# A four-layer graph network: where small weights are loaded, semaphores cleared, a table stored and the output finished

## What was changed

Twelve column vectors of 2 KB (two of them in halves of larger tiles), the bias `b1c` and the three small MLP weights are loaded by SyncE at the start of the first stage, ahead of the record store; `cols_in` and `late_in` are waited for where they are first needed. `Wo` and `bor` go into the room of the key table `tk3` and are loaded during the weighted sums of layer 0. `renew` clears each run of neighbouring semaphores with one instruction. The key/value table is stored during the block of the query product `q2`. In layer 3 `x + beta` is formed at the start of the logits stage, and the end is one block, `finish`, which multiplies by gamma, adds and stores node block by node block.

```diff
...
             ln_scalar(a, e, s, src, dst, func)
-def node_linear(e, name, srcs, dstT, gb, funcT, lin, evac, ln=None, needs=(), before=None):
+def node_linear(e, name, srcs, dstT, gb, funcT, lin, evac, ln=None, needs=(), before=None, sync=None):
...
     G = KC // 4
     R = 4
     with nc.Block() as block:
+        if sync:
+            @block.sync
+            def _(sp):
+                sync(sp)
+
         @block.vector
         def _(v):
             if ln:
...
         @block.sync
         def _(sp):
+            for sem, tile, src in e.early:
+                sp.dma_start(tile, src, allow_slow_non_contiguous=True).then_inc(sem, 16)
             sp.wait_ge(ph_ready, 1)
             sp.dma_start(e.rec.rearrange("(p j) f -> p (j f)", p=P), e.phantom.rearrange("p j f -> p (j f)")).then_inc(filled, 16)
             sp.wait_ge(filled, 16)
...
         e = self.e
         ln_scalar(a, e, self.ln, e.h, e.t0, ACT.Identity)
+        a.wait_ge(e.cols_in, 16 * 4)
+
         def turn(b):
             a.wait_ge(self.turned, b + 1)
             for c in range(4):
...
                 st.settle()
                 st(v.tensor_tensor(e.fac[:, :, :], e.fac[:, :, :], e.fack[:, :, :], ALU.add))
                 st.settle()
+            v.wait_ge(e.late_in, 16 * 12)
             st(v.tensor_tensor(e.fac[:, :, :], e.fac[:, :, :], e.srt[:, :, F_W:F_W + 1].to_broadcast([P, NT, 8]), ALU.mult))
             st.settle()
             for c in range(6):
...
             @block.gpsimd
             def _(g):
                 gather_loop(g, e, name, e.srcI, table, e.gb0, msg, got.sems)
+
+            @block.sync
+            def _(sp):
+                for sem, tile, src in prefetch:
+                    sp.dma_start(tile, src).then_inc(sem, 16)
         else:
             @block.sync
             def _(sp):
...
             steps(v, [(2, statistics), (2, scales), (1, lower), (4, attributes_lower), (0, product)])
-def logits_l3(e):
+def logits_l3(e, out_in):
     H = 8
     nc = e.nc
     got = RingRows(e)
     stored = e.sem("a3_stored")
-    turned, rows, ready, added, leaked, dests = (
-        e.sem(f"a3_{f}") for f in ("turned", "rows", "ready", "added", "leaked", "dests"))
+    turned, rows, ready, added, leaked, dests, shifted = (
+        e.sem(f"a3_{f}") for f in ("turned", "rows", "ready", "added", "leaked", "dests", "shifted"))
     with nc.Block() as block:
         @block.gpsimd
         def _(g):
...
                                        op0=ALU.mult, op1=ALU.max).then_inc(leaked, 1)
                 hold(v, (leaked, it + 1), (turned, it))
                 v.tensor_tensor(e.lg[:, :, 0:H], e.lg3[:, :, :], e.fac[:, bass.ds(it * U, U), :], ALU.mult).then_inc(ready, 1)
+            v.wait_ge(out_in, 32)
+            for b in range(NB):
+                v.tensor_tensor(e.x[:, b, :], e.x[:, b, :], e.beta[:, :], ALU.add).then_inc(shifted, 1)
             ring_turns(v, turn)
+            v.wait_ge(shifted, NB)
         @block.tensor
         def _(pe):
...
             with nc.Block() as block:
                 @block.gpsimd
                 def _(g):
-                    for handle in sems.held:
-                        g.sem_clear(handle)
+                    numbers = sorted(handle.num for handle in sems.held)
+                    ends = [k for k in numbers if k + 1 not in numbers]
+                    for first, last in zip([k for k in numbers if k - 1 not in numbers], ends):
+                        g.sem_clear(range(first, last + 1))
             sems.scope.close()
             sems.held.clear()
...
         e.carry = sb("carry", [16, P + 1])
+        e.gnc, e.bnc, e.gqc, e.bqc = (sb(name, [P, 4]) for name in ("gnc", "bnc", "gqc", "bqc"))
+        e.gkvc, e.bkvc = sb("gkvc", [P, 8]), sb("bkvc", [P, 8])
         layer0 = ExitStack()
+        e.b1c = sb("b1c", [P, 16], F32, layer0)
+        e.Wm1 = sb("Wm1", [8, 64], F32, layer0)
+        e.Wm2 = sb("Wm2", [64, 64], F32, layer0)
+        e.Wm3 = sb("Wm3", [64, 64], F32, layer0)
         e.g1c, e.b1lc, e.g2c, e.b2lc = (sb(name, [P, 4], F32, layer0) for name in ("g1c", "b1lc", "g2c", "b2lc"))
         s1 = ExitStack()
-        e.tk3 = sb("tk3", [P, NB, 3, D], BF16, s1)
+        e.tk3f = sb("tk3", [P, NB * 3 * D // 2], F32, s1)
+        e.tk3 = e.tk3f[:, :].bitcast(BF16).rearrange("p (b k n) -> p b k n", b=NB, k=3)
         with ExitStack() as sc:
             e.phantom = e.srt
             e.nodeno = sb("nodeno", [P, NB * P], F32, sc)
...
             e.emb = sb("emb", [P, 8, 8], F32, sc)
             e.loads0 = [(e.emb.rearrange("p k h -> p (k h)"),
                          i["L3_gnn_et_emb"].rearrange("k (h a) -> a (k h)", a=1).to_broadcast([P, 64]))]
+            e.cols_in, e.late_in = e.sem("cols_in"), e.sem("late_in")
+            e.early = [(e.cols_in, e.g1c[:, :], column(i["L0_gnn_ln1_g"])), (e.cols_in, e.b1lc[:, :], column(i["L0_gnn_ln1_b"])),
+                       (e.cols_in, e.g2c[:, :], column(i["L0_gnn_ln2_g"])), (e.cols_in, e.b2lc[:, :], column(i["L0_gnn_ln2_b"])),
+                       (e.late_in, e.Wm1[:, :], i["L1_gnn_W_mlp1"]), (e.late_in, e.Wm2[:, :], i["L1_gnn_W_mlp2"]),
+                       (e.late_in, e.Wm3[:, :], i["L1_gnn_W_mlp3"]), (e.late_in, e.b1c[:, :], column(i["L0_gnn_b1"]))]
+            e.early += [(e.late_in, tile, column(i[f"L2_gnn_{w}"])) for tile, w in (
+                (e.gnc[:, :], "no_g"), (e.bnc[:, :], "no_be"), (e.gqc[:, :], "hq_g"), (e.bqc[:, :], "hq_be"),
+                (e.gkvc[:, 0:4], "hk_g"), (e.gkvc[:, 4:8], "hv_g"), (e.bkvc[:, 0:4], "hk_be"), (e.bkvc[:, 4:8], "hv_be"))]
             e.ROWS_AT = 41
             e.Wqkv_in = e.sem("Wqkv_in")
             with ExitStack() as s2:
...
                 e.tk_ = sb("tk_", [P, NB, D], F32, s2)
                 e.tout = sb("tout", [P, QueriesKeysValues.SLOTS, D], F32, s2)
                 e.rest = sb("rest", [P, NB, D], F32, s2)
-                load(e, "w0a", [(e.g1c[:, :], column(i["L0_gnn_ln1_g"])), (e.b1lc[:, :], column(i["L0_gnn_ln1_b"])),
-                                (e.g2c[:, :], column(i["L0_gnn_ln2_g"])), (e.b2lc[:, :], column(i["L0_gnn_ln2_b"]))],
+                load(e, "w0a", [],
                      [(e.Wqkv_in, e.Wqkv[:, :, :], rows(i["L0_gnn_Wqkv"])), (e.Wqkv_in, e.bqkv[:, :], line(i["L0_gnn_bqkv"]))])
                 node_ln(e, "n0", e.x, e.h, ACT.Relu)
                 scatter_records(e, QueriesKeysValues(e))
...
         renew()
         with layer0 as sc:
+            e.Wo = e.tk3f[:, 0:4 * D].rearrange("p (c n) -> p c n", c=4)
+            e.bor = e.tk3f[:, 4 * D:5 * D]
+            wo_in = e.sem("wo_in")
             with ExitStack() as s2:
-                e.Wm1 = sb("Wm1", [8, 64], F32, s2)
-                e.Wm2 = sb("Wm2", [64, 64], F32, s2)
-                e.Wm3 = sb("Wm3", [64, 64], F32, s2)
                 e.fin = sb("fin", [P, U, 8], F32, s2)
                 e.fT = sb("fT", [8, U * P], F32, s2)
                 e.hh1 = sb("hh1", [64, U * P], F32, s2)
                 e.hh2 = sb("hh2", [64, U * P], F32, s2)
                 e.h3 = sb("h3", [64, U * P], F32, s2)
-                load(e, "wm", [(e.Wm1[:, :], i["L1_gnn_W_mlp1"]), (e.Wm2[:, :], i["L1_gnn_W_mlp2"]),
-                               (e.Wm3[:, :], i["L1_gnn_W_mlp3"])])
                 edge_buffers(e, sb, s2)
                 logits_l0(e, RadialLayers(e))
                 segment_softmax(e, "s0", 8, False)
-                weighted_sums(e, "b0", 8, e.tv)
+                weighted_sums(e, "b0", 8, e.tv, [(wo_in, e.Wo[:, :, :], rows(i["L0_gnn_Wo"])), (wo_in, e.bor[:, :], spread(i["L0_gnn_bo"]))])
                 divide_sums(e, "d0", 8, "max")
-            s1.close()
             with ExitStack() as s2:
                 e.h1 = sb("h1", [P, NB, D], F32, s2)
-                e.Wo = sb("Wo", [P, 4, D], F32, s2)
-                e.bor = sb("bor", [P, D], F32, s2)
                 e.W1 = sb("W1", [P, 4, 4 * D], F32, s2)
-                e.b1c = sb("b1c", [P, 16], F32, s2)
                 e.W2 = sb("W2", [P, 16, D], F32, s2)
                 e.b2r = sb("b2r", [P, D], F32, s2)
                 e.uT = sb("uT", [P, 4, NB * P], F32, s2)
                 e.W1_in, e.W2_in = e.sem("W1_in"), e.sem("W2_in")
-                load(e, "w0b", [(e.Wo[:, :, :], rows(i["L0_gnn_Wo"])), (e.bor[:, :], spread(i["L0_gnn_bo"])),
-                                (e.b1c[:, :], column(i["L0_gnn_b1"]))],
+                load(e, "w0b", [],
                      [(e.W1_in, e.W1[:, :, :], rows(i["L0_gnn_W1"])), (e.W2_in, e.W2[:, :, :], rows(i["L0_gnn_W2"])),
                       (e.W2_in, e.b2r[:, :], spread(i["L0_gnn_b2"]))])
...
                         steps(v.tensor_tensor(e.h[:, b, :], e.h[:, b, :], e.bor[:, :], ALU.add))
                 node_linear(e, "wo", [e.t0], e.hT, None, ACT.Copy, [(e.Wo[:, :, :], None)],
                             lambda v, b, n, ps: v.tensor_tensor(e.h1[:, b, :], ps[:, :], e.h[:, b, :], ALU.add),
-                            before=h_and_bias)
```

(88 more changed lines are left out.)

## The program it belongs to

```python
h = relu(layernorm(x)); x = x + L0(h)   # q, k, v; logits q[src].k[dst]; softmax by dst; @ Wo; feed-forward
h = relu(layernorm(x)); x = x + L1(h)   # radial MLP of the edges (W_mlp1..4), products, sums by receiver
h = relu(layernorm(x)); x = x + L2(h)   # k, v = mlp([h[src], edge_attr]), q = mlp(h); softmax by dst; mlp
h = relu(layernorm(x)); x = x + L3(h)   # graph attention, then:
# L3: out = segment_sum(msg, dst) + h
#     return (out - mean) / sqrt(var + eps) * ln_gamma + ln_beta
```

## Where the time went without the edit

| | |
|---|---|
| time, median of 3 runs | 2558.46 us (2556.69 to 2561.3) |
| profiled execution, its own time | 2560.84 us |
| its span in the trace | 2559.1 us |
| TensorE busy | 1938.4 us (76%) |
| VectorE busy | 1392.4 us (54%) |
| GpSimd busy | 925.0 us (36%) |
| ScalarE busy | 793.2 us (31%) |
| mean granted TensorE clock | 0.868 of full speed |

### Profiler output for the unedited kernel

How to read it: one execution, slowest core, us unless ns; L and a number is a source line. 1 busy time by engine, 2 the same in 40 slices (tenths; PEclk the granted TensorE clock), 3 DMA queues, 4 the chain that set the end, 5 groups by cost and what they waited for, 6 DMA issues and landing times. The chain is left out here.

```text
span 2559.1 us, 35898 instructions
## 1 busy us (share of the span) xinstructions
PE 1938.4 (76%) x7586; PEld 1153.6 (45%) x7599; DVE 1392.4 (54%) x3308; ACT 793.2 (31%) x1894; POOL 925.0 (36%) x939
## 2 busy tenths in 40 slices
PE   5580069689499699994849999999997598545593
PEld 2230023245254344443428888888885354323251
DVE  5765467556200365881247777777775473221465
ACT  0210024300211100551137777777775000201000
POOL 0188055075000274640014444444442000057470
PEclk9795589889699899997979999999999799755797
DMA  1110456265490274753044444444441560110471
GB/s 52 56 44 7 100 174 181 55 192 163 160 351 1 92 224 135 207 148 132 0 146 130 141 142 142 141 141 141 142 138 66 198 224 1 33 25 7 125 205 52
DMA packets 158746, 308.14 MB, mean 120 GB/s; under 512 B 52201, under 2 KB 70136, under 8 KB 158037
## 3 DMA queue, kind: packets, MB, share of 16 engines
q0 software_dynamic: 65392, 195.72, 25.9%
q1 hardware_dynamic: 89836, 107.81, 13.1%
q10 hardware_dynamic: 3449, 3.81, 0.5%
HBM read 245.58 MB, written 61.60 MB: 120 GB/s over the span
## 5 line engine op out<-in xcount | busy, mean ns | idle before, releaser
L740 POOL DMA_INDIRECT gb<-d_ts,srcI x168 | 161.4, 961 | 347.4 <-ACTq L1220 253.1
L1035 PE MATMUL psum<-gb,oh 128*128 128x512 f32 x504 | 281.5, 649 | 0.0
L1552 ACT ACTIVATE units<-psum,bkvc,gkvc 128x128 f32<-128x128 f32 x632 | 229.5, 473 | 1.0 <-PE psum L1510 0.8
L740 POOL DMA_INDIRECT sg<-d_tes,srcI x84 | 79.5, 946 | 318.0 <-POOLq L222 292.7
L1012 DVE TENSOR_TENSOR gb<-gb,wt 128x512 f32<-128x512 f32 x252 | 172.5, 685 | 0.2 <-issue 0.2
L1457 POOL DMA_INDIRECT d_lgd<-lg,oslot x79 | 79.6, 1008 | 257.0 <-DVE lg L1608 252.4
L1324 PE MATMUL psum<-msgs,marks 128*128 128x512 f32 x336 | 169.1, 628 | 3.5 <-DVE msgs L1285 2.5
L1010 DVE TENSOR_SCALAR oh<-lane,dloc 128x128 f32<-128x128 f32 x252 | 73.9, 293 | 154.2 <-PE psum L1035 99.8
L1453 POOL DMA_INDIRECT gkv<-d_tkv,osrc x79 | 76.9, 973 | 217.7 <-POOLq L1395 185.9
L1032 PEld LDWEIGHTS psum<-wt,oh 128*128 128x128 f32 x504 | 93.4, 195 | 115.7 <-issue 114.7
L1241 ACT ACTIVATE msgs<-t,srt 128x128 f32<-128x128 f32 x252 | 78.2, 388 | 202.5 <-DVE t L1269 191.7
(11 more groups left out here) (324 smaller groups left out, 4300.8 us busy)
## 6 DMA issues: line engine op xcount, KB each, us to landing
d_vd<-zeros SPq DMA_DIRECT2D x7, 3072.0 KB, 24.2
gb<-d_vd SPq DMA_DIRECT2D x21, 1024.0 KB, 5.5
W<-in_L_gnn_W SPq DMA_DIRECT2D x2, 4096.0 KB, 19.5
spread<-d_dlocd SPq DMA_DIRECT2D x6, 896.0 KB, 6.0
h3r<-d_h3d SPq DMA_DIRECT2D x84, 64.0 KB, 3.4
ea<-in_edge_attr SPq DMA_DIRECT2D x78, 64.0 KB, 1.8
Wqkv<-in_L_gnn_Wqkv SPq DMA_DIRECT2D x1, 3072.0 KB
d_h3d<-h SPq DMA_DIRECT2D x21, 128.0 KB, 2.3
```

The source lines that it names most:

```text
L740: g.indirect_dma_start(buf[:, t % ring, :], None, table[:, :], bass.IndirectOffsetOnAxis(ap=index[:, t:t + 1], axis=0)).then_inc(got[t % r ...
L1035: pe.matmul(e.acc[:, bass.ds(blk * D, D)], e.oh[:, u, :], e.gb2[:, u, :], start=False, stop=True, skip_group_check=True).then_inc(used, 1)
L1552: i = a.activation(e.units[:, (4 * k + c) * P:(4 * k + c + 1) * P], e.ps[3 + k][:, c * P:(c + 1) * P], ACT.Relu, scale=e.gkvc[:, 4 * k + c ...
```

## Expected

Where the change acts, every engine stands behind a DMA, semaphore clears or one engine's chain. Savings 14 + 6 + 4.5 + 4.3 + 3 + 3.3 + 10.5 = 45.6 us, net 41.6, gave 2517 us, range 2505 to 2531.

## On the chip

Run time went down by 1.7%.

The changed kernel takes 2514.31 us (median of 4 runs, 2512.03 to 2516.09) where the kernel before takes 2559.0 us: 44.7 us less, a ratio of 0.9825 (95% interval 0.9808 to 0.9842). The profiled execution has a span of 2514.2 us at a mean granted TensorE clock of 0.872; before, 2559.1 us at 0.868. TensorE is busy 1940.6 us, VectorE 1392.1 us and ScalarE 793.3 us, as before within 3 us. So idle time went, not work.

The account below looks back on a forecast made before the run.

Parts of the forecast that it names:

- Clears: At four semaphore renewals SyncE waited 16.5 us for 241 single clears; a few range clears should leave about 2.5, saving 14.
- The key/value table stored behind the query product: In the 10.3 us store, this table is two thirds of 3.9 MB; behind the query product it hides, saving 6 us.
- Wo and its bias loaded early: Load block of Wo, W1 and W2: 1.3 MB less ahead of its last issue saves 4 to 5 us.
- the long last issue of that block: Load block of Wo, W1 and W2: its last issue alone stands 13.39 us for queue room and holds the block.
- Small loads moved to the start: Columns before `w2a` save 4.3 us, four in `w0a` 3, the `wm` block 3.3; loading at the very start costs 3.
- The end: After ScalarE's last work: earlier VectorE finish and partly hidden output store together give 10 to 11 us.
- VectorE's part: At the end, by block, two of three passes run behind ScalarE's 3.6 us, so VectorE ends some 6 us earlier.
- the store of the first four blocks: In the 13.9 us output store at the end, only these blocks' 4 us hide.
- One DMA engine for the last 113 rows: Final store: the last block, 226 KB at 26 GB/s on one of 16 engines, keeps about 8.7 us.
- The strongest way to the other side: Early columns delay the first stage 20 us and half-clock TensorE eats the rest: 2564 us; chance of slower 0.01.
- The net forecast of 41.6 us: Whole kernel: savings of 45.6 us, less 3 for early small loads and 1 for Wo among the gathers.

## Afterwards

### Why the prediction was right

The main cause of the gain of 44.7 us is that every part of the change takes time out of places where all engines stand still, so each part arrives at the end nearly in full. The largest is the clearing of semaphores: 241 single clears became five range clears, and SyncE's wait there fell from 16.5 to 2.3 us. The five parts, undone one by one, gave back 13.2 us (clears), 10.2 (the end), 10.4 (small loads), 3.9 (Wo) and 6.5 (key/value store), together 44.2 us. Each of these has an interval of 3.5 to 6 us to either side, so that they add up so closely is partly luck. What carries the account is that each part also shows in its own rows of the traces.

- **Clears, forecast 14 us, since every engine waits for GpSimd there.** SyncE's wait at the four renewals fell by 14.2 us; with single clears put back it was 16.7 us and the kernel took 13.2 us more. This is the largest part.
- **The key/value table stored behind the query product instead of after it, forecast 6 us.** The wait for the tables fell from 10.3 to 4.5 us, and putting the store back cost 6.5 us. The product did not get slower by it.
- **Wo and its bias loaded early, so that 1.3 MB less stand ahead of W1 and W2, forecast 4 to 5 us.** The load block ahead of the feed-forward went from 19.5 to 14.3 us. Wo and its bias, put back alone, lengthened it by 4.4 us; the 8 KB bias `b1c`, put back with the small loads, by 1.2, which the forecast did not count apart. The forecast took the long last issue of that block, 13.39 us, as the sign of what stands ahead. That issue hardly changed, to 13.29 us. The block got shorter ahead of it: the issues of W1 and W2 fell from 4.64 to 0.92 us, and the three issues before them, 1.45 us together, are gone.
- **Small loads moved to the start, forecast 4.3 + 3 + 3.3 us less 3 us there.** The block ahead of layer 2 lost 4.8 us. From the first issue of the block of the first layer's columns to VectorE's next instruction it was 4.2 us and is 1.3. The block of the MLP weights went, and cost 3.4 us when it was put back. The price in the trace was 2.6 us: the first load block began at 90.5 us instead of 87.9, and at 87.3 with the small loads put back. Of these, 1.45 us are the first block itself, which ended later. The other 1.2 us lie in the counting loop behind it, which no edit touches. From the first to the last start of its VectorE instruction it took 45.3 us after the change and 44.1 before, and 43.7 to 45.1 in the other runs with early small loads. The forecast had not named the way of the price: sixteen issues held SyncE until 25 us, and the record store behind them, and no longer the edge lists on ScalarE's queue, ended the first block.
- **The end, one block in place of three, forecast 10 to 11 us.** It gave 10.1 us, from 41.2 to 31.1 us between VectorE's first instruction after the last product and the end, and 10.2 us when put back. VectorE's part is 6.4 us, forecast 6. Of the store of the first four blocks 4 us were to hide. SyncE's wait fell by only 2.4 us: these blocks were through 3.7 us after VectorE's last add before, and still 1.0 us after it now. Two block boundaries fewer and a shorter issue made up the rest, and they were not in the forecast. So the sum is right in part by luck.
- **One DMA engine for the last 113 rows.** The forecast kept 8.7 us of the output's wait for this reason. The reason is confirmed, the size was short: the one engine worked 10.5 us, and with the 113 rows stored as 112 and 1 the wait fell from 11.5 to 1.6 us. The Trainium skill states the rule in "DMA: Bandwidth & Descriptors", section "Why a DMA increments its semaphore by 16 and not by 1": a transfer uses the largest number of engines up to 16 that divides the slowest dimension of both its sides. 113 is a prime, and by that rule it gets one engine; the DMA share of 0.07, one in sixteen, and the split store agree.
- **The strongest way to the other side** was a first stage 20 us later and a low TensorE clock behind it that eats the rest of the gain. The first load block began 2.6 us later; the granted clock of the whole was 0.872 against 0.868.

The net forecast of 41.6 us was 3 us short of the 44.7. The parts in the trace sum to 46.5 (14.2 clears, 5.8 store, 5.3 and 4.8 the two large load blocks, 2.9 and 3.4 the two small ones, 10.1 end) less 3.3 (2.6 at the start, 0.7 where beta is now added to x in layer 3's logits), which is 43.2. The remaining 1.7 us of the span lie in unchanged loops and are less than what such loops differ by between runs.

### What to carry to other kernels

Where all engines meet at the end of each stage, sum what one engine does alone inside the meeting: single semaphore clears, long DMA issues, table stores. Such time came off nearly in full here. Look at the number of rows of every exposed transfer: after this change the costliest single thing left at the end was that 113 rows went through one DMA engine, and storing them as 112 and 1 took 9.6 us off. Work put at the very start of a queue still delays what stands behind it there.

### What the runs showed of the hardware

- 244 single semaphore clears in four renewals cost 14.4 us more than five range clears (SyncE's waits were 16.7 against 2.3 us), about 59 ns for each; one clear itself is 37 to 38 ns long in the trace, a range clear 181 to 354 ns.
- The store of 113 rows of 2 KB kept one DMA engine of 16 busy for 10.5 us, at 26 GB/s for most of it. As 112 rows and 1 row it left a wait of 1.6 us in place of 11.5.
- A DMA issue on SyncE can stand long. The issues of two weights of 4 MB and one bias took 14.2 us together, and 17.6 us with 1.25 MB issued ahead of them. One 2 KB column of 512 single elements took 8.76 us, issued behind four such columns, a column of 2048 elements and three small weights.
- Of two gather instructions on GpSimd issued beside five VectorE adds of 128x512 in fp32, the second took 1.49 us, and 0.97 us without the adds; the first took 0.98 us either way.
- Runs of one kernel on one chip differed by up to 11 us (2520.7 to 2531.67), and an unchanged stage of 812 matmuls by 4 us, with a granted clock of 0.96 or 0.97. Parts of 4 us were therefore read from their own rows in the trace and not from the total.
